# Expert 0's input gathered by matrix products on the core, the low parts of its weights by TensorE, and the token lists moved beside its products

## The chip, the core and the metric

The kernel runs as one program on one core of a Trainium2 chip. The metric is the time of one execution in microseconds (us) on the device: the median of three executions, 196.8 us (196.56 to 196.9). One more execution was profiled; all durations and places below come from it.

## What is computed

The reference is a cross-attention-like mixing followed by a mixture of experts, on 4 batches of 256 tokens of width 256 (1024 tokens):

```python
sim = einsum('bhnd,bhmd->bnm', Q, K) / (sqrt(d) * H)       # Q, K from ctx_512, [4, 256, 256]
threshold = top_k(sim, 76)[0][:, :, -1:]
A = sigmoid(sim) * (sim >= threshold); A = (A + A^T) * 0.5
x = x + (1 - gamma) * layernorm(x) + gamma * A
xf = layernorm(x)                                          # 1024 rows of 256
top_v, top_i = top_k(xf @ router_w.T, 2)                   # 8 experts, 2 for each token
probs = softmax(top_v)
y_e = (silu(xf @ gate_e.T) * (xf @ up_e.T)) @ down_e.T     # gate, up: [688, 256]; down: [256, 688]
x = x + sum over the token's two experts of probs * y_e
```

The reference computes all experts for all tokens; the kernel computes each expert for its own tokens only.

## The kernel before

The work is written out by hand, one instruction stream for each engine, tied by semaphores. Tokens are in 8 tiles of 128, in two groups (g) of 4 tiles.

**Attention, up to about 50 us.** TensorE computes the similarities; VectorE finds each row's threshold (`find_threshold`), then `choose`, which also sums a flag that some row was missed; a product with ones (L417) spreads that flag over the partitions, and VectorE reads it at L1028. `mask` (L910) writes the attention, `symmetrise` on TensorE (L423, L426) adds its transpose, `residual` on VectorE (L918) forms x2 and its statistics, and GpSimd makes the scale of the layer norm (L1254 to L1258). ScalarE meanwhile splits expert 0's weights: L659 writes `w_hi`, the weights rounded to fp32r, a format that TensorE multiplies in one pass. Then it forms the residual's base `xs` (L662).

**Routing.** `turn_sum` transposes x2 (L437), `logits` multiplies by the router (L446), `pick` on VectorE (L931 to L947) takes the two best experts, `ranks` on TensorE (L455 to L462) counts each token's place in its expert, `place` (L967 to L985) turns the place into one-hot tables, and `token_ids` (L472) multiplies them into lists of token numbers in PSUM. VectorE reads the lists (L1056 to L1063) and signals `gather_listed`. The normalised rows xn, with the routing weights, have been stored to a scratch tensor in device memory by SyncE (L353). GpSimd gathers the rows of the first three experts from there by indirect DMA (L1264), three DMAs for each expert (128, 128 and 32 rows; an expert has room for 288 tokens, and rarer overflow is handled by a loop at the end that this input doesn't enter).

**Experts, 8 times.** `x_transpose` turns the gathered rows (L501); ScalarE writes `xt_hi` (L699), VectorE `xt_lo` (L1075), the rest that fp32r dropped. `gate_up` makes gate and up in 6 blocks (L511, L512 with the low weights, L517 with the low input), ScalarE the silu (L704, L707), VectorE the product `hid` (L1083, L1088), and the two split it again (`h_hi` L712, `h_lo` L1097). `down_transposed` (L552) multiplies by the down weights; `y_transpose` (L562) turns the result back, VectorE weighs it (L1113), GpSimd adds it to the output by indirect DMA (L1274). The split of the next expert's weights runs beside: `w_high` on ScalarE (L719), `w_low` on VectorE (L295, L302), in two slots of weights, so that SyncE loads expert e once expert e-2 has been split (L357). For expert 0 the low weights are made by VectorE between the lists and the first products. A block of `gate_up` waits for the `hid` of two blocks earlier, since they share a bank of PSUM.

`keep_clock_up` (L378) issues products of ones that nobody reads; they stand at the end of the attention, before `x_transpose(0)` and in it.

```python
            keep_clock_up(10, GB[1])
            pe.wait_ge(xnt_ready, B)
            pe.wait_ge(lists_ready, 1)
            x_transpose(0)
            keep_clock_up(3, GB[1])
            pe.wait_ge(extras_ready, 1)
            for e in range(E):
```

## Time and profile before

| | |
|---|---|
| median of 3 executions | 196.8 us |
| the profiled execution's own time | 196.49 us |
| its span in the profile | 194.8 us |
| TensorE (PE) busy | 160.2 us, 82% |
| VectorE (DVE) busy | 146.9 us, 75% |
| ScalarE (ACT) busy | 106.5 us, 55% |
| GpSimd (POOL) busy | 84.3 us, 43% |

The span is the time from the first to the last instruction of the profile; 1.69 us of the execution's time lie around it. PE stands for matmuls and PEld for the loads of their stationary operand, which overlap them; a queue's own waits are shown with a q (DVEq). The clock that TensorE was granted is 0.50 (1.2 GHz) or 1.00 (2.4 GHz) of full speed. An instruction's duration contains its pipeline, so that the next one of the same engine starts some 0.1 us before it ends; what a row of several instructions takes is best read from the start of the row behind it.

### The profile page before, as it was taken

The numbers are of one execution on the slowest core, as the hardware profiler recorded it, in microseconds if no ns is written. First come the engines' busy times: TensorE is split into PE (matmuls) and PEld (weight loads), VectorE is DVE, ScalarE is ACT, GpSimd is POOL, SyncE is SP. The second block draws the span as 40 slices with busy tenths as digits, with TensorE's granted clock in tenths as the row PEclk, the third lists the DMA queues.
The fourth block names the chain that finished last, engine by engine and source line by source line (L and its number), as shares of the span: only waits on it lengthen the run. The fifth ranks groups of instructions, "written<-read, shape, count | busy, mean of one in ns | idle before, by whom it ended". The sixth has DMA issues, their size and how long they took to land.

```text
span 194.8 us, 3347 instructions
## 1 busy us (share of the span) xinstructions
PE 160.2 (82%) x1155; PEld 154.2 (79%) x1155; DVE 146.9 (75%) x420; ACT 106.5 (55%) x227; POOL 84.3 (43%) x96
## 2 busy tenths in 40 slices
PE   6940007999639899999999999999999999999930
PEld 5830007899639799999999999999999999999920
DVE  5599999887978489589679679769769859855410
ACT  2076999015630287477477477577577587544100
...
GB/s 96 284 374 361 66 2 0 2 3 108 111 220 53 73 194 319 33 351 105 42 355 170 43 307 223 28 315 226 35 297 243 28 62 17 39 0 59 0 53 0
DMA packets 18498, 25.81 MB, mean 132 GB/s; under 512 B 6832, under 2 KB 12464, under 8 KB 18480
## 3 DMA queue, kind: packets, MB, share of 16 engines
...
## 4 chain that ended last, share of the span: by engine, by line
PE 65%; DVE 21%; issue 3%; POOL 3%; DMA 3%; ACT 0%; ACTq 0%; DVEq 0%; POOLq 0%
PE ps L552 17%; PE ps L511 12%; PE ps L517 12%; PE ps L512 12%; PE ps L501 3%; PE ps L562 2%; POOL out L1274 2%; DVE work L854 2%; DVE work L859 2%; PE ps L382 1%; PE ps L423 1%; DVE stats_sim L794 1%; DMA ctx_sb<-in_ctxT 1%; DVE stats L804 1%; DMA xg<-xn_rows,gather_ids 1%
## 5 line engine op out<-in xcount | busy, mean ns | idle before, releaser
L1274 POOL DMA_INDIRECT out<-y,scatter_ids x24 | 39.5, 1646 | 55.2 <-DVE y L1113 50.1
L511 PE MATMUL ps<-xt_hi,w_hi 128*128 128x288 f32 (+1 forms) x176 | 50.3, 301 | 0.1
L512 PE MATMUL ps<-xt_hi,w_lo 128*128 128x288 f32 (+1 forms) x176 | 49.4, 295 | 0.0
L295 DVE TENSOR_TENSOR w_lo<-raw,w_hi 128x688 fp32r<-128x688 f32 (+2 forms) x48 | 39.9, 849 | 0.2
L517 PE MATMUL ps<-xt_lo,w_hi 128*128 128x288 f32 (+1 forms) x176 | 38.1, 298 | 0.0
L1264 POOL DMA_INDIRECT xg<-xn_rows,gather_ids x24 | 27.7, 1156 | 13.6 <-issue 7.0
L511 PEld LDWEIGHTS ps<-xt_hi,w_hi 128*128 128x128 f32 (+1 forms) x176 | 32.6, 185 | 0.5 <-DVE att L1083 0.4
L512 PEld LDWEIGHTS ps<-xt_hi,w_lo 128*128 128x128 f32 (+1 forms) x176 | 32.8, 187 | 0.0
L719 ACT CAST w_hi<-raw 128x688 fp32r<-128x688 f32 (+1 forms) x42 | 32.5, 791 | 0.2
L378 PE MATMUL ps<-ones_f 128*128 128x128 f32 x84 | 15.6, 357 | 20.0 <-DVEq L1019 18.9
L378 PEld LDWEIGHTS ps<-ones_f 128*128 128x128 f32 x84 | 14.5, 266 | 20.1 <-DVEq L1019 19.0
L517 PEld LDWEIGHTS ps<-xt_lo,w_hi 128*128 128x128 f32 (+1 forms) x176 | 28.0, 186 | 0.2 <-DVE xt_lo L1075 0.2
L552 PE MATMUL ps<-h_hi,w_hi 128*128 128x288 f32 (+1 forms) x84 | 25.2, 305 | 0.0
L707 ACT ACTIVATE att<-ps 128x288 f32<-128x288 f32 (+1 forms) x40 | 16.4, 411 | 15.1 <-PE ps L517 14.5
L552 PE MATMUL ps<-h_lo,w_hi 128*128 128x288 f32 (+1 forms) x84 | 24.6, 296 | 0.0
L1088 DVE TENSOR_TENSOR att<-att,ps 128x288 f32<-128x288 f32 (+1 forms) x40 | 17.9, 447 | 8.0 <-PE ps L517 7.8
L712 ACT CAST h_hi<-att 128x288 fp32r<-128x288 f32 (+2 forms) x48 | 20.6, 429 | 5.7 <-DVE att L1088 5.1
L1097 DVE TENSOR_TENSOR h_lo<-att,h_hi 128x288 fp32r<-128x288 f32 (+2 forms) x48 | 21.6, 449 | 0.2
L552 PE MATMUL ps<-h_hi,w_lo 128*128 128x288 f32 (+1 forms) x70 | 20.7, 296 | 0.0
L552 PEld LDWEIGHTS ps<-h_hi,w_hi 128*128 128x128 f32 (+1 forms) x84 | 15.8, 188 | 0.3
L552 PEld LDWEIGHTS ps<-h_lo,w_hi 128*128 128x128 f32 (+1 forms) x84 | 15.8, 189 | 0.0
L1083 DVE TENSOR_TENSOR att<-att,ps 64x288 f32<-64x288 f32 x8 | 3.7, 457 | 15.2 <-ACT att L704 15.2
...
## 6 DMA issues: line engine op xcount, KB each, us to landing
...
```

Of the source, the lines that this page charges most:

```text
L295: return ns.tensor_tensor(w_lo[slot][:, c0:c1], raw[slot][:, c0:c1], w_hi[slot][:, c0:c1].bitcast(F32), ALU.subtract)
L378: nc.tensor.matmul(ps[:, bank, 0:P], ones_f[:], ones_f[:], start=True, stop=True)
L511: nc.tensor.matmul(out, w_hi[s][:, c:c + width], xt_hi[:, k, :], start=(k == 0), stop=False)
L512: nc.tensor.matmul(out, w_lo[s][:, c:c + width], xt_hi[:, k, :], start=False, stop=False)
L517: last = nc.tensor.matmul(out, w_hi[s][:, c:c + width], xt_lo[:, k, :], start=False, stop=(k == KC - 1))
L552: last = nc.tensor.matmul(ps[:, YT[k], 0:CAP], w[e % 2][0:rows, c + k * P:c + (k + 1) * P], h[:, i * CAP:(i + 1) * CAP], start=(i == 0 and ...
L712: nc.scalar.copy(h_hi[rows, i * CAP:(i + 1) * CAP], hid[i % 3][rows, :]).then_inc(h_hi_ready, 1)
L719: nc.scalar.copy(piece(w_hi[e % 2], i), piece(raw[e % 2], i)).then_inc(w_hi_ready, 1)
L1088: nc.vector.tensor_tensor(hid[i % 3][rows, :], silu[i % 2][rows, :], ps[rows, UB[i % 2], 0:CAP], ALU.mult)\
L1097: nc.vector.tensor_tensor(h_lo[rows, at], hid[i % 3][rows, :], h_hi[rows, at].bitcast(F32), ALU.subtract)\
L1264: pool.indirect_dma_start(out=xg[e % XG_SLOTS][t][:], out_offset=None, in_=scratch, in_offset=bass.IndirectOffsetOnAxis(ap=gather_ids[0:ro ...
L1274: pool.indirect_dma_start(out=out_rows, in_=y[e % 2][t][:], in_offset=None, out_offset=bass.IndirectOffsetOnAxis(ap=scatter_ids[0:rows, c: ...
```

## The change

- **Low weights of expert 0.** TensorE makes them: for each of 8 chunks of up to 512 columns, the identity times the raw weights (fp32) minus the identity times `w_hi` (fp32r) in PSUM, and one smaller piece for the last down rows; ScalarE copies each chunk out, between its other work. The product that spreads the missed flag stands between chunks 6 and 7. `symmetrise(0)` waits for the last copy.
- **Input of expert 0.** Instead of gather, transposes and split: ScalarE writes xn a second time, rounded to fp32r (`xn_hi`), VectorE the rest (`xn_lo`) and a one-hot matrix of slots for each tile (`first_slots`), and 32 products of 288 columns (`columns`) give `xt_hi` and `xt_lo` in PSUM directly.
- **Lists.** `ranks(1)` comes ahead of them; the one-hot tables have a copy for each group; `one_hots` and `token_ids` stand between expert 0's blocks. GpSimd gathers expert 1's rows first.
- **Expert 0 on VectorE.** `hid` has 5 buffers in place of 3; expert 1's low weights come in one piece behind expert 0's last `h_low`. `down_transposed(0)` is cut before its last two blocks, with `x_transpose(1)` between.
- **Loads.** Expert 2's weights are loaded as soon as expert 0's are split, ahead of the stores of x2 and xn on SyncE's queue.
- All `keep_clock_up` but the one at the start are gone. The count of overflowing experts is made during expert 1.

```diff
+LOW_CHUNKS = [(c, min(c + 512, REST_AT)) for c in range(0, REST_AT, 512)]
+LOW_BANKS = [3, 0, 1, 2, 4, 5, 3, 0, 1]
...
+XNT, LOG, IDS, MISSED = [4, 5], [6, 7], 4, 7
+COLS_HI, COLS_LO = [4, 5], [2, 3]
...
+HIDS = 5
...
+        xn_hi, xn_lo = (w[1][:, 0:NT * H].rearrange("p (j h) -> p j h", h=H) for w in (w_hi, w_lo))
+        slot_hot = [w[1][:, NT * H:NT * H + TPG * CAP].rearrange("p (r s) -> p r s", s=CAP) for w in (w_hi, w_lo)]
...
-        hid = [att_room[:, (2 + i) * CAP:(3 + i) * CAP] for i in range(3)]
+        hid = [att_room[:, (2 + i) * CAP:(3 + i) * CAP] for i in range(HIDS)]
...
             load_expert(0)
             load_expert(1)
+            sp.wait_ge(w_lo_ready, NP)
+            load_expert(2)
             for g in range(NG):
...
-            sp.wait_ge(gathered[0][2], 16)
-            for e in range(2, E):
+            for e in range(3, E):
...
-            pe.wait_ge(searched, 1)
-            keep_clock_up(11, XNT[0])
-            pe.wait_ge(missed_ready, 1)
-            nc.tensor.matmul(ps[:, IDS, 0:1], ones_f[:], missed_sum[:], start=True, stop=True).then_inc(missed_done, 1)
+            def sum_missed():
+
+                pe.wait_ge(missed_ready, 1)
+                nc.tensor.matmul(ps[:, MISSED, 0:1], ones_f[:], missed_sum[:], start=True, stop=True).then_inc(missed_done, 1)
+
+            def low_parts():
+
+                pe.wait_ge(raw_loaded[0], 16 * LOADS)
+                pe.wait_ge(minus_ready, 1)
+                pe.wait_ge(sim_copied, B)
+                pe.wait_ge(signs_counted, TPB * len(passes))
+                for n, (c0, c1) in enumerate(LOW_CHUNKS):
+                    if n == 7:
+                        sum_missed()
+                    if n >= 6:
+                        pe.wait_ge(low_read, n - 5)
+                    out = ps[:, LOW_BANKS[n], 0:c1 - c0]
+                    nc.tensor.matmul(out, ident[:], raw[0][:, c0:c1], start=True, stop=False)
+                    pe.wait_ge(w_hi_ready, 1 + max(i for i in range(NP) if PIECES[i][0] < c1))
+                    nc.tensor.matmul(out, minus_ident[:], w_hi[0][:, c0:c1], start=False, stop=True).then_inc(low_done, 1)
+                pe.wait_ge(low_read, 3)
+                out, rest = ps[0:REST, LOW_BANKS[-1], 0:H], slice(REST_AT, W_COLS)
+                nc.tensor.matmul(out, ident[0:REST, 0:REST], raw[0][0:REST, rest], start=True, stop=False)
+                nc.tensor.matmul(out, minus_ident[0:REST, 0:REST], w_hi[0][0:REST, rest], start=False, stop=True)\
+                  .then_inc(low_done, 1)
+
+            low_parts()
...
+            def columns(g, part):
+
+                banks, rows, ready, done = ((COLS_HI, xn_hi, xn_hi_ready, columns_hi),
+                                            (COLS_LO, xn_lo, xn_lo_ready, columns_lo))[part]
+                for r in range(TPG):
+                    j = g * TPG + r
+                    pe.wait_ge(slots_ready, j + 1)
+                    pe.wait_ge(ready, j + 1)
+                    for k in range(KC):
+                        last = nc.tensor.matmul(ps[:, banks[k], 0:CAP], rows[:, j, k * P:(k + 1) * P],
+                                                slot_hot[g][:, r, :], start=(j == 0), stop=(j == NT - 1))
+                if g == NG - 1:
+                    last.then_inc(done, 1)
...
-            keep_clock_up(10, XNT[0])
+            pe.wait_ge(low_read, len(LOW_BANKS))
             symmetrise(0)
...
             logits(2)
             logits(3)
+            columns(0, 0)
+            ranks(1)
+            columns(0, 1)
+            columns(1, 0)
+            columns(1, 1)
             pe.wait_ge(missed_seen, 1)
-            token_ids(0)
-            ranks(1)
-            token_ids(1)
...
-            keep_clock_up(10, GB[1])
-            pe.wait_ge(xnt_ready, B)
-            pe.wait_ge(lists_ready, 1)
-            x_transpose(0)
-            keep_clock_up(3, GB[1])
-            pe.wait_ge(extras_ready, 1)
-            for e in range(E):
+            gate_up(0, 0)
+            gate_up(0, 1)
+            gate_up(0, 2)
+            token_ids(0)
+            gate_up(0, 3)
+            token_ids(1)
+            gate_up(0, 4)
+            gate_up(0, 5)
+            pe.wait_ge(lists_ready, 2)
+            down_transposed(0, range(NB - 2))
+            pe.wait_ge(x_ready, 1)
+            x_transpose(1)
+            down_transposed(0, range(NB - 2, NB))
+            for e in range(1, E):
                 for i in range(NB):
                     gate_up(e, i)
-                    if e and i == (0 if e == E - 1 else 2):
+                    if i == (0 if e == E - 1 else 2):
                         y_transpose(e - 1)
                 if e < E - 1:
-                    if e:
-                        pe.wait_ge(y_ready, len(TILE_ROWS) * e)
-                    else:
-                        pe.wait_ge(x_ready, 1)
+                    pe.wait_ge(y_ready, len(TILE_ROWS) * e)
                     x_transpose(e + 1)
-                    down_transposed(e)
+                    down_transposed(e, range(NB))
...
+            act.wait_ge(const_ready, 1)
+            nc.scalar.activation(minus_ident[:], ident[:], ACT.Copy, scale=-1.0).then_inc(minus_ready, 1)
...
+            def low_part(n):
+                act.wait_ge(low_done, n + 1)
+                c0, c1 = LOW_CHUNKS[n]
+                nc.scalar.copy(w_lo[0][:, c0:c1], ps[:, LOW_BANKS[n], 0:c1 - c0]).then_inc(low_read, 1)
+
+            low_part(0)
+            low_part(1)
             act.wait_ge(ln1_ready, 2)
             for j in range(NT):
+                if j in (2, 4, 5, 6, 7):
+                    low_part({2: 2, 4: 3, 5: 4, 6: 5, 7: 6}[j])
                 nc.scalar.activation(xs[:, j, :], xs[:, j, :], ACT.Identity, scale=ln_scale[:, j:j + 1],
                                      bias=ln_bias[:, j:j + 1]).then_inc(base_ready, 1)
+
+            low_part(7)
+            act.wait_ge(low_done, len(LOW_BANKS))
+            nc.scalar.copy(w_hi[0][0:REST, REST_AT:W_COLS], ps[0:REST, LOW_BANKS[-1], 0:H]).then_inc(low_read, 1)
+            act.wait_ge(low_read, len(LOW_BANKS))
+            act.sem_inc(w_lo_ready, NP)
...
+            def normalise_high(b):
+                act.wait_ge(ln2_ready, b + 1)
+                for j in range(b * TPB, (b + 1) * TPB):
+                    nc.scalar.activation(xn_hi[:, j, :], x2[:, j, :], ACT.Identity, scale=rstd2[:, j:j + 1],
+                                         bias=nmr2[:, j:j + 1]).then_inc(xn_hi_ready, 1)
...
             probabilities(0)
+            normalise_high(0)
             sum_turned(2)
+            normalise_high(1)
             sum_turned(3)
+            normalise_high(2)
             normalise(2)
+            normalise_high(3)
...
+                if e == 0:
+                    act.wait_ge(columns_hi, 1)
+                    nc.scalar.copy(xt_hi[:], ps[:, COLS_HI[0]:COLS_HI[1] + 1, 0:CAP]).then_inc(x_hi_ready, 1)
+                    return
+                act.wait_ge(x_transposed, e)
...
+                    if e == 1:
+                        act.wait_ge(columns_lo, 1)
...
+                if e == 0:
+                    dve.wait_ge(columns_lo, 1)
+                    nc.vector.tensor_copy(xt_lo[:], ps[:, COLS_LO[0]:COLS_LO[1] + 1, 0:CAP]).then_inc(x_ready, 1)
...
+            def first_slots(g):
+
+                dve.wait_ge(rank_done, g + 1)
+                j = slice(g * TPG, (g + 1) * TPG)
+                ranks_of = ps[:, LOG[g], RANK_AT:RANK_AT + TPG * E].rearrange("p (r e) -> p r e", e=E)
+                step(nc.vector.scalar_tensor_tensor(slot_of[:, j], ranks_of[:, :, 0], 1.0, picked[:, j, 0],
+                                                    ALU.add, ALU.mult))
+                for r in range(TPG):
+                    nc.vector.tensor_scalar(slot_hot[g][:, r, :], iota_slot[:], slot_of[:, g * TPG + r:g * TPG + r + 1],
+                                            None, ALU.is_equal).then_inc(slots_ready, 1)
+
+            def rows_low(g):
+
+                j = slice(g * TPG, (g + 1) * TPG)
+                dve.wait_ge(xn_ready, (g + 1) * TPG)
+                dve.wait_ge(xn_hi_ready, (g + 1) * TPG)
+                nc.vector.tensor_tensor(xn_lo[:, j, :], xn[:, j, 0:H], xn_hi[:, j, :].bitcast(F32), ALU.subtract)\
+                  .then_inc(xn_lo_ready, TPG)
...
             def place(g):
 
                 dve.wait_ge(rank_done, g + 1)
-                if g:
-                    dve.wait_ge(ids_done, g)
...
+            def one_hots(g):
+
                 bl, bh = [P, P, 2 * TPG], [P, E * MAXT, 2 * TPG]
...
-            nc.vector.sem_inc(searched, 1)
...
             pick(0)
             residual(3)
             weights(0)
+            first_slots(0)
+            pick(1)
+            rows_low(0)
+            first_slots(1)
+            rows_low(1)
+            weights(1)
             place(0)
-            pick(1)
-            weights(1)
+            x_lo(0)
             place(1)
+            hidden(0, 0)
+            one_hots(0)
+            hidden(0, 1)
+            one_hots(1)
+            hidden(0, 2)
+            h_low(0, 0)
...
             nc.vector.tensor_copy(gather_ids[:, 0:E * MAXT], idm[:]).then_inc(gather_listed, 1)
+            nc.vector.tensor_copy(counts[:], ps[:, LOG[NG - 1], COUNT_AT:COUNT_AT + E]).then_inc(lists_ready, 1)
...
+                    if e == 0:
+                        dve.wait_ge(gathered[0][t], 16)
...
+            hidden(0, 3)
+            h_low(0, 1)
+            hidden(0, 4)
+            h_low(0, 2)
+            hidden(0, 5)
+            for i in range(3, NB):
+                h_low(0, i)
             for i in range(len(GU_PIECES)):
-                w_low(0, i)
-            x_lo(0)
+                w_low(1, i)
+            x_lo(1)
             for i in range(len(GU_PIECES), NP):
-                w_low(0, i)
-            for e in range(E):
+                w_low(1, i)
+            for e in range(1, E):
...
+                if e < E - 1:
                     weigh_transposed(e - 1)
+                if e == 1:
+                    count_extras()
...
-            for e in range(XG_SLOTS):
+            for e in (1, 0, 2):
                 gather(e)
-            pool.wait_ge(lists_ready, 1)
+            pool.wait_ge(lists_ready, 2)
```

Three places show what moved. First TensorE from the router's sum to the first product of `symmetrise`. `raw` are the weights as loaded, `minus_ident` is minus the identity, `x` is the masked attention. Before:

```order
L410 MATMUL ps<-rw,ones_f 128x8 x2
L378 MATMUL ps<-ones_f 128x128 x11
L417 MATMUL ps<-missed_sum,ones_f 128x1
L378 MATMUL ps<-ones_f 128x128 x10
L423 MATMUL ps<-x,ident 128x256
```

and now, from the seventh chunk on (six chunks like the first pair stand ahead of it):

```order
L447 MATMUL ps<-raw,ident 128x512
L449 MATMUL ps<-w_hi,minus_ident 128x512
L433 MATMUL ps<-missed_sum,ones_f 128x1
L447 MATMUL ps<-raw,ident 128x448
L449 MATMUL ps<-w_hi,minus_ident 128x448
L452 MATMUL ps<-raw,ident 64x256
L453 MATMUL ps<-w_hi,minus_ident 64x256
L462 MATMUL ps<-x,ident 128x256
```

The products of ones around the flag's sum have become the chunks, and the flag's sum now stands behind seven of them.

Second TensorE between the second group's logits and expert 0's first block. Before:

```order
L446 MATMUL ps<-rw_centred,xnT 128x8 x8
L472 MATMUL ps<-id_hi,oh_lo 128x64 x8
L455 MATMUL ps<-picked,ones_h 128x8 x8
L458 MATMUL ps<-picked,earlier 128x32
L462 MATMUL ps<-picked,ones_h 128x32 x4
L462 MATMUL ps<-picked,ones_h 128x24
L462 MATMUL ps<-picked,ones_h 128x16
L462 MATMUL ps<-picked,ones_h 128x8
L472 MATMUL ps<-id_hi,oh_lo 128x64 x8
L378 MATMUL ps<-ones_f 128x128 x10
L501 MATMUL ps<-ident,xg 128x128 x2
```

and now (the rows named `w_hi` and `w_lo` are `columns`: xn and the slots live in slot 1 of the weights):

```order
L485 MATMUL ps<-rw_centred,xnT 128x8 x8
L515 MATMUL ps<-w_hi 128x288 x8
L494 MATMUL ps<-picked,ones_h 128x8 x8
L497 MATMUL ps<-picked,earlier 128x32
L501 MATMUL ps<-picked,ones_h 128x32 x4
L501 MATMUL ps<-picked,ones_h 128x24
L501 MATMUL ps<-picked,ones_h 128x16
L501 MATMUL ps<-picked,ones_h 128x8
L515 MATMUL ps<-w_hi,w_lo 128x288 x8
L515 MATMUL ps<-w_lo,w_hi 128x288 x8
L515 MATMUL ps<-w_lo 128x288 x8
L564 MATMUL ps<-xt_hi,w_hi 128x288
```

The list products are gone from here, and four runs of eight products of 288 columns have come.

Third VectorE from the first group's slots to expert 0's first `hid` (`att` is the room that holds silu and hid). Now:

```order
L1090 TENSOR_SCALAR w_hi<-iota_slot,slot_of 128x288 x4
L1021 MAX lmax<-ps 128x8 x4
L1026 TENSOR_TENSOR diff<-lmax 128x4
L1027 TENSOR_TENSOR diff_scaled<-diff,rstd 128x4
L1029 MAX_INDEX lidx<-lmax,ps 128x8 x4
L1035 TENSOR_TENSOR onehot<-iota_e,lidx 128x64
L1037 TENSOR_TENSOR picked<-onehot 128x32
L1098 TENSOR_TENSOR w_lo<-xn,w_hi 128x1024
L1087 SCALAR_TENSOR_TENSOR slot_of<-ps,picked 128x4
L1090 TENSOR_SCALAR w_lo<-iota_slot,slot_of 128x288 x4
L1098 TENSOR_TENSOR w_lo<-xn,w_hi 128x1024
```

where before `oh_hi`, `oh_lo` and `id_hi` of group 0 stood ahead of the second `pick`, and `weights`, `place` and the tables of group 1 behind it.

## Rows read from the trace of the kernel before

**Rows 1.** The page, busy time, share of the span and instructions of each engine.

```profile
PE 160.2 (82%) x1155; PEld 154.2 (79%) x1155; DVE 146.9 (75%) x420; ACT 106.5 (55%) x227; POOL 84.3 (43%) x96
```

**Rows 2.** Windows: stretch, its us, busy of PE, PEld, DVE, ACT, POOL, clock, DMA.

```profile
81.28:96.16 14.88, 14.88 (x114) 14.67 (x113) 11.89 (x24) 10.05 (x20) 6.93 (x4) 1.00 0.62 166
```

**Rows 3.** Chain of waits in time order, lists to expert 1: start us, us, what.

```profile
57.88 1.18 PE ps L472 x8
...
62.46 2.71 DMA xg<-xn_rows,gather_ids
...
66.28 0.76 DVE xt_lo L1075
...
69.38 0.40 PE ps L511
...
76.72 4.72 PE ps L552 x34
```

**Rows 4.** Timeline of TensorE: start us, us, operation, idle ahead and its releaser.

```profile
30.67 4.78 PE L378 MATMUL ps<-ones_f 128*128 128x128 f32 x22 [18.91 <-DVEq L1019]
38.49 0.70 PE L423 MATMUL ps<-x,ident 128*128 128x256 f32 x2
...
49.90 1.91 PE L446 MATMUL ps<-rw_centred,xnT 128*128 128x8 f32 x16
53.17 1.15 PE L472 MATMUL ps<-id_hi,oh_lo 128*128 128x64 f16 x8 [1.36 <-DVE id_hi L985]
...
67.46 0.30 PE L511 MATMUL ps<-xt_hi,w_hi 128*128 128x288 f32 x1
...
75.88 0.84 PE L501 MATMUL ps<-ident,xg 128*128 128x128 f32 x6
...
81.28 0.30 PE L511 MATMUL ps<-xt_hi,w_hi 128*128 128x288 f32 x1
```

**Rows 5.** Timeline of ScalarE.

```profile
25.98 4.22 ACT L659 ACTIVATE w_hi<-raw 128x688 fp32r<-128x688 f32 x6
30.12 4.03 ACT L662 ACTIVATE xs<-xs,ln_bias,ln_scale 128x256 f32<-128x256 f32 x8
42.74 0.60 ACT L676 ACTIVATE xnT<-ps 128x512 f32<-128x512 f32 x1 [8.60 <-PE ps L437]
```

**Rows 6.** Timeline of VectorE.

```profile
36.64 0.16 DVE L1028 TENSOR_SCALAR missed_any<-ps 128x1 int32<-128x1 f32 x1
...
52.95 0.38 DVE L931 MAX8 lmax<-ps 128x8 f32<-128x8 f32 x4
...
54.70 0.16 DVE L953 TENSOR_SCALAR first_of<-lidx 128x8 f32<-128x8 uint32 x1
...
59.35 0.18 DVE L1061 CAST gather_ids<-idm 128x64 uint32<-128x64 f32 x1
...
60.42 3.27 DVE L295 TENSOR_TENSOR w_lo<-raw,w_hi 128x688 fp32r<-128x688 f32 x4
...
69.35 0.45 DVE L1088 TENSOR_TENSOR att<-att,ps 128x288 f32<-128x288 f32 x1
69.84 0.30 DVE L1095 CAST h_hi<-att 64x288 fp32r<-64x288 f32 x1
```

**Rows 7.** Windows of one microsecond, columns as in rows 2.

```profile
34.00:35.00 1.00, 1.00 (x7) 1.00 (x6) 0.96 (x6) 0.14 (x1) 0.00 (x0) 0.50 0.00 0
35.00:36.00 1.00, 0.81 (x7) 0.62 (x7) 0.75 (x7) 0.00 (x0) 0.00 (x0) 1.00 0.00 0
...
52.00:53.00 1.00, 0.00 (x0) 0.00 (x0) 1.00 (x4) 0.82 (x2) 0.92 (x2) 0.54 1.04 361
...
62.00:63.00 1.00, 1.00 (x8) 0.89 (x8) 1.00 (x3) 0.00 (x0) 0.70 (x2) 0.84 0.33 97
```

**Rows 8.** Timeline of GpSimd, gathers: the first, and one while VectorE was idle.

```profile
59.84 1.07 POOL L1264 DMA_INDIRECT xg<-xn_rows,gather_ids  x1 [6.55 <-DVE gather_ids L1061]
...
65.23 0.95 POOL L1264 DMA_INDIRECT xg<-xn_rows,gather_ids  x1 [0.31 <-issue]
```

122 lines of the change are left out of this document (64 added, 58 removed).

## The prediction

> **What bounds the kernel now.** The page says that TensorE is busy for 82% of the span and VectorE for 75% [rows 1]; an average, so the windows come next. One whole expert, from its first gate product to the next expert's, takes 14.88 us, and TensorE is busy in all 14.88 of them while VectorE needs 11.89 [rows 2]. From the first gate product of expert 1 at 81.28 [rows 4] to the end nothing but TensorE's own work counts, and a change that lets that product start earlier moves the end by as much. So I ask only when it will start. The chain of waits tells what holds it: the last list product (57.88 + 1.18), VectorE's reading of the list, the gather (third DMA landed at 62.46 + 2.71 = 65.17), the transposes, the two halves of the split (66.28 + 0.76), the first block, then a short hold for `hid` until 69.38 [rows 3]. The change takes expert 0 out of that chain.
>
> The sum is made against the profiled execution, 196.49 us; the median of the three shown is 0.31 above it. A difference of 0.2% (0.4 us) is about what a measurement of this kernel can tell from none.
>
> **The start of the attention's second half.** Unit prices of TensorE: 11 fp32 products of 128 columns took 4.78 us at half clock, 0.43 each [rows 4], so 512 columns cost 1.74 at half and 0.87 at full clock. The 34 down products of 288 columns in fp32r took 4.72, 0.139 each at full clock [rows 3]; 512 columns are 0.25 full, 0.49 half. A chunk costs 1.12 or 2.23 us. The first waits for the first piece of `w_hi`: ScalarE began it at 25.98 and needs 0.70 for each of six [rows 5]; the new `minus_ident` ahead of it is an activation of 128 columns. Between 0 and the 0.50 of one with 256 (`xs`, rows 5) I take 0.25. So pieces come from 26.95 to 30.45, and from 26.95 TensorE is never idle. In the trace the clock rose between 34 and 35 to full by 35 [rows 7] after products that ran unbroken from 30.67, 4.3 us; the same 4.3 give 31.3 here. Chunk 0 ends at 27.4, 1 at 29.7, 2 at 31.7, chunks 3 to 6 at full clock at 36.2, the flag's sum at 36.4. VectorE read the flag at 36.64 [rows 6], so that costs nothing. Chunk 7 and the rest end at 37.9. ScalarE is later: 30.45, plus `xs` 4.03 [rows 5], plus eight copies of 512 columns at 0.5 (the xnT copy of 512 lasts 0.60, 0.1 of it under the next [rows 5]) and a short one of 0.3, gives 38.8. `symmetrise(0)` waits for that copy and starts at 38.95 where it started at 38.49 [rows 4]: **plus 0.45**.
>
> **Up to expert 0's first block.** The second logits ended at 49.90 + 1.91 = 51.8 [rows 4]. Add 0.45, and 0.4 because ScalarE's `xn_hi` of batch 1 (two activations, 1.0) stands ahead of its last xnT copy: 52.6. VectorE's second `pick` took 52.95 to 54.70 [rows 6], 1.75; ahead of it stood 2.25 us of `place` and tables, now 0.2 plus four slot operations. For these the rows bound 0.2 (the CAST of 288 columns is 0.30 long) to 0.37 (the two-input one, 0.45) [rows 6]; I take 0.37, the safe end, and `pick` ends at 54.65. Then `xn_lo` of group 0 (1024 columns; 688 took 3.27/4 = 0.82, so 1.2) to 55.85, slots of group 1 to 57.5, `xn_lo` to 58.7, `weights` and `place` to 60.1.
>
> The Trainium skill (VectorE: DVE Perf Modes, Mode 2×_2P) says that an operation with one tensor source in SBUF runs two results per cycle, fp32 too. By it the slots would cost 0.2 and the sum below would be 0.3 smaller, since `pick` then waits for the logits instead.
>
> TensorE has 32 `columns` products, 0.139 each at full clock and 0.28 at half. The clock fell at 52 [rows 7], right behind the logits of 8 columns, with TensorE idle for only 0.2 us; the same run of small products stands there now, so I take half clock from 52. Eight products run from 52.6 to 54.8, `ranks(1)` to 55.6, then `columns(0, 1)` from 55.9, when `xn_lo` is there, to 58.1 and `columns(1, 0)` to 60.2. After 4.3 us of unbroken products, as above, the clock is back at 60.2, and the last eight end at 61.3. VectorE copies `xt_lo` (0.76, rows 3) and the last two products of the first block follow: that block ends at **62.5**, where the second block started at 67.46 before [rows 4].
>
> **Expert 0.** Blocks 1 to 5 took 67.46 to 75.88 [rows 4] with 0.3 of hold in them: 8.1. The 16 list products are now in TensorE's stream; 8 took 1.15 at half clock [rows 4]. At full clock between half of that and all of it, I take 0.8: 1.6 in all. Down products and transposes are 4.72 and 0.7 [rows 3, 4]. One wait is new: `x_transpose(1)` comes straight behind the lists. They end 6.5 us behind the first block, VectorE reads them 0.65 later. Before, the third gather landed 5.65 behind `gather_ids` (59.35 + 0.18 = 59.53, rows 6, to 65.17, rows 3), so now at 12.8, where TensorE arrives at 12.6 with four down blocks done: 0.3. Sum: 62.5 + 8.1 + 1.6 + 5.4 + 0.3 = 77.9 against 81.28: **minus 3.4**.
>
> **Expert 1.** VectorE ends expert 0's last `h_low` 11.6 us behind the first block, four pieces of low weights (3.27, rows 6) take it to 14.9, and TensorE wants them at 15.4: covered by 0.5. Behind come `x_lo` and two more pieces, so the first `hid` of expert 1 is ready at 17.9 + 0.1 where the third block wants it at 17.8, less what waits add: **plus 0.35**, against 0 in that place before (that expert was fully busy, rows 2). VectorE then has 3 us spare in each expert and catches up.
>
> Hidden: GpSimd's `iota_slot` (in its first 6 us, nothing waits for it before 15); the load of expert 2 on SyncE's queue from 39 to 44, ahead of stores whose data come at 43 and 51, the first needed only by the scatters; ScalarE's second xn, beside `pick`; the count of overflows, in VectorE's slack. If the load's issue were not covered, the store of xn would be late, but the gather asks for it only at 69.
>
> Total: minus 3.05, 193.4 for the profiled execution and **193.7 as a median**. Each step's bounds: the clock never low there, first block at 61.2 (minus 1.3), list products at 0.6 (minus 0.4): 192.0. The clock up only in expert 0's second block: plus 0.6 for `columns(1, 1)` and the first block at half, and 0.8 for half of the next: 195.1.
>
> **Rivals.**
> *The clock stays low in the low parts.* Their products have a wait between the first and the second piece of each chunk, unlike the ones in rows 4; if that keeps the clock down, each of the six chunks 1 to 6 costs 2.23: the flag's sum comes at 41, the last copy at 44.5, and `symmetrise(0)` starts 6.1 us late in place of 0.45. That is slower than before: 199.4. It decides the sign if the clock is not up by about 39, when three more chunks have cost 1.1 each. Against it: when the clock is low TensorE is behind `w_hi`, so no wait is left. A milder form, up one or two chunks late, gives 195.
>
> *The gather of expert 1 is late.* VectorE runs `h_low` and low weights while GpSimd prepares three DMAs for a transpose that TensorE already waits for. If each were held for one VectorE operation of 0.45 it would land 1.1 to 1.4 late: 194.9. The Trainium skill (SBUF — State Buffer, Who interferes with whom) states such a hold, for a VectorE operation with two inputs in SBUF against a GpSimd one that reads SBUF. By the trace it is not seen: a gather issued beside the low weights took 1.07, one beside an idle VectorE 0.95 [rows 8], 0.12 apart.
>
> *The columns gain nothing over the gather.* If TensorE or VectorE needs 3 us more for them than I count, the order of expert 0 keeps only what the gather cost: 196.6, no change. Nothing in the rows asks for it.
>
> **Chances.** The forecast with its bounds of clock and lists, 192.0 to 195.1: 0.80. Low parts a chunk or two late, 195: 0.05. Gather late, 194.9: 0.05. No gain: 0.04. Low parts cold throughout, 199.4: 0.04. Something not seen, either side: 0.02. The range, 192.0 to 195.3, leaves out some of the edges. Faster by over 0.2% 0.92, within it 0.03, slower 0.05.
>
> **What would show it.** `symmetrise(0)` at 38.9; clock full from about 31.3 and again from about 60; first block of expert 0 done near 62.5, first gate product of expert 1 near 77.9; a hold under half a microsecond at its third block, and 14.88 us for each expert behind it. Wrong if `symmetrise(0)` comes after 40, if the clock is low beyond 63, or if TensorE waits over 1 us ahead of `x_transpose(1)`.

## The result, and the profile after the change

The changed kernel takes 196.47 us (median of 20 executions, 195.07 to 198.32); the kernel before, on the same chip, takes 197.20 (20 executions, 196.51 to 198.13). The ratio is 0.9954, with a 95% interval of 0.9933 to 0.9975. So it is faster, by 0.9 us by the ratio, where 3.1 were forecast, and its median lies outside the range of 192.0 to 195.3. The profiled execution took 195.71 us with a span of 194.0. The ratios here and below leave out executions over 1.5% above the fastest of their kernel; medians and ranges hold them all.

The page of the changed kernel, busy times (compare rows 1):

```profile
PE 165.8 (85%) x1132; PEld 153.2 (79%) x1132; DVE 146.7 (76%) x425; ACT 114.8 (59%) x245; POOL 88.7 (46%) x97
```

Its timeline of TensorE, at the places of rows 4 and at every wait that is new (start us, us, operation, idle ahead and its releaser):

```profile
38.47 0.70 PE L462 MATMUL ps<-x,ident 128*128 128x256 f32 x2 [0.46 <-ACT w_hi L736]
...
61.67 0.30 PE L564 MATMUL ps<-xt_hi,w_hi 128*128 128x288 f32 x1
...
64.88 1.17 PE L525 MATMUL ps<-id_hi,oh_lo 128*128 128x64 f16 x8
...
75.48 0.31 PE L556 MATMUL ps<-ident,xg 32*128 32x32 f32 x2 [0.24 <-DMA xg<-xn_rows,gather_ids]
...
77.40 0.29 PE L564 MATMUL ps<-xt_hi,w_hi 128*128 128x288 f32 x1
...
87.10 0.39 PE L564 MATMUL ps<-xt_hi,w_hi 128*112 128x288 f32 x1 [1.66 <-DVE att L1070]
...
89.37 0.41 PE L556 MATMUL ps<-ident,xg 128*128 128x128 f32 x2 [0.43 <-DMA xg<-xn_rows,gather_ids]
90.21 0.68 PE L556 MATMUL ps<-ident,xg 128*128 128x128 f32 x4 [0.43 <-DMA xg<-xn_rows,gather_ids]
...
95.44 0.29 PE L564 MATMUL ps<-xt_hi,w_hi 128*128 128x288 f32 x1
```

Its windows, answering to rows 7 and 2:

```profile
31.00:32.00 1.00, 1.00 (x5) 0.47 (x3) 1.00 (x6) 1.00 (x3) 0.00 (x0) 0.90 0.00 0
...
52.00:53.00 1.00, 1.00 (x5) 1.00 (x6) 0.57 (x6) 1.00 (x3) 0.91 (x3) 0.50 1.03 356
...
58.00:59.00 1.00, 1.00 (x8) 1.00 (x7) 0.86 (x6) 0.00 (x0) 0.00 (x0) 0.75 0.00 0
...
95.44:110.31 14.87, 14.87 (x114) 14.66 (x113) 11.89 (x24) 10.04 (x20) 9.24 (x7) 1.00 0.67 186
```

The reader is to see a gain and its loss. Expert 1's first gate product came at 77.40, 3.88 us before its old place at 81.28 [rows 4]. Expert 2's came at 95.44, only 0.72 before the old 96.16 [rows 2], and expert 2 took 14.87 us, as ever. So 3.2 us were lost inside expert 1: it took 18.04 us in place of 14.88. The three waits from 87.10 to 90.21 are 2.52 of them; the rest lies about the restarts behind them (a first product of 0.39 where one takes 0.13 in the stream).

What TensorE waited for stands in the chain of waits (start us, us, what), which now runs through GpSimd. The issues between are in the timeline of GpSimd (compare rows 8):

```profile
69.31 0.29 issue
69.59 1.07 POOL xg L1401
...
83.11 0.30 issue
83.42 6.75 DMA xg<-xn_rows,gather_ids
90.21 0.68 PE ps L556 x4
90.89 4.72 PE ps L605 x34
```

```profile
70.97 1.07 POOL L1401 DMA_INDIRECT xg<-xn_rows,gather_ids  x1 [0.30 <-issue]
72.35 1.62 POOL L1401 DMA_INDIRECT xg<-xn_rows,gather_ids  x1 [0.30 <-issue]
74.28 3.27 POOL L1401 DMA_INDIRECT xg<-xn_rows,gather_ids  x1 [0.30 <-issue]
77.85 2.15 POOL L1401 DMA_INDIRECT xg<-xn_rows,gather_ids  x1 [0.30 <-issue]
80.30 0.87 POOL L1401 DMA_INDIRECT xg<-xn_rows,gather_ids  x1 [0.30 <-issue]
81.47 1.64 POOL L1401 DMA_INDIRECT xg<-xn_rows,gather_ids  x1 [0.30 <-issue]
```

And this is what VectorE did meanwhile:

```profile
73.49 3.22 DVE L310 TENSOR_TENSOR w_lo<-raw,w_hi 128x688 fp32r<-128x688 f32 x4
76.63 0.75 DVE L1057 TENSOR_TENSOR xt_lo<-ps,xt_hi 128x576 fp32r<-128x576 f32 x1
77.30 1.55 DVE L310 TENSOR_TENSOR w_lo<-raw,w_hi 128x768 fp32r<-128x768 f32 x2
78.77 0.41 DVE L317 TENSOR_TENSOR w_hi<-raw,w_hi 64x256 fp32r<-64x256 f32 x1
...
85.63 0.47 DVE L1238 TENSOR_SCALAR y<-ps,xg 32x256 f32<-32x256 f32 x1 [1.60 <-DMA xg<-xn_rows,gather_ids]
...
86.59 0.45 DVE L1070 TENSOR_TENSOR att<-att,ps 128x288 f32<-128x288 f32 x1
```

The gathers go in the order of experts 1, 0, 2, three tiles each. Five of the nine took 0.87 to 1.07 us; the third, the fourth, the fifth and the seventh took 1.62, 3.27, 2.15 and 1.64. The fourth ended at 77.55, 0.84 behind the end of a run of four operations with both inputs in SBUF (73.49 + 3.22; the next, at 76.63, reads PSUM for one of them). The fifth ended at 80.00, 0.82 behind the last of the next such run (78.77 + 0.41). So each looks like a gather that was held to the end of the run and then took its usual 0.9. The third does not: it ended at 73.97, while three `h_low` with two inputs and the first pieces of the low weights followed each other without a gap from 72.38 to 76.71.

The rows of expert 0's last tile were issued by 81.17 and came at 85.63; the second tile of expert 2, for which TensorE waited last, was issued from 83.42 and landed 6.75 us behind that start. VectorE waited 1.60 us for expert 0's rows, to weigh its result, with the `hid` of expert 1's fourth block queued behind, and TensorE ran out of work at its sixth.

Three theories came out of this: **T1**, the issues are held by VectorE's two-input operations; **T2**, the landings are late because of expert 3's weight load, issued from 79.2 us (before, SyncE's queue waited for expert 0's last gather ahead of the loads of experts 2 and 3); **T3**, the weighing stands too early in VectorE's order.

### The profile page after: what moved, and what is told of

Read it like the earlier page. It is cut to its first block, busy times and chain, and to the rows that moved or that the text cites. A ratio compares the mean times of both kernels' runs of the same rounds, so it can differ in the third digit from the quotient of the medians.

```text
span 194.0 us, 3347 instructions
## 1 busy us (share of the span) xinstructions
PE 165.8 (85%) x1132; PEld 153.2 (79%) x1132; DVE 146.7 (76%) x425; ACT 114.8 (59%) x245; POOL 88.7 (46%) x97
## 4 chain that ended last, share of the span: by engine, by line
PE 67%; POOL 8%; DVE 8%; DMA 5%; ACT 5%; issue 4%; ACTq 0%; POOLq 0%; DVEq 0%
PE ps L605 15%; PE ps L570 10%; PE ps L564 10%; PE ps L565 10%; POOL xg L1401 6%; PE ps L447 4%; DMA xg<-xn_rows,gather_ids 3%; PE ps L515 2%; PE ps L616 2%; PE ps L556 2%; POOL out L1411 2%; PE ps L462 2%; PE ps L465 2%; PE ps L485 2%; PE ps L398 1%
## 5 line engine op out<-in xcount | busy, mean ns | idle before, releaser
L1411 POOL DMA_INDIRECT out<-y,scatter_ids x24 | 40.5, 1688 | 40.7 <-DVE y L1238 32.6
L1401 POOL DMA_INDIRECT xg<-xn_rows,gather_ids x24 | 30.6, 1274 | 23.2 <-DVE gather_ids L1212 16.2
L310 DVE TENSOR_TENSOR w_lo<-raw,w_hi 128x688 fp32r<-128x688 f32 (+2 forms) x42 | 34.8, 849 | 0.2
L447 PE MATMUL ps<-raw,ident 128*128 128x512 f32 (+1 forms) x16 | 10.9, 768 | 11.0 <-ACT minus_ident L709 11.0
L1238 DVE TENSOR_SCALAR y<-ps,xg 128x256 f32<-128x256 f32 (+1 forms) x24 | 10.4, 473 | 5.5 <-PE ps L628 3.8
```

The lines of the kernel that those rows point to most:

```text
L310: return ns.tensor_tensor(w_lo[slot][:, c0:c1], raw[slot][:, c0:c1], w_hi[slot][:, c0:c1].bitcast(F32), ALU.subtract)
L447: nc.tensor.matmul(out, ident[:], raw[0][:, c0:c1], start=True, stop=False)
L1401: pool.indirect_dma_start(out=xg[e % XG_SLOTS][t][:], out_offset=None, in_=scratch, in_offset=bass.IndirectOffsetOnAxis(ap=gather_ids[0:ro ...
L1411: pool.indirect_dma_start(out=out_rows, in_=y[e % 2][t][:], in_offset=None, out_offset=bass.IndirectOffsetOnAxis(ap=scatter_ids[0:rows, c: ...
```

## The experiments

Each kernel was timed beside the kernel before on the same chip. Profiled executions differ in their start: `symmetrise(0)`, behind code that is the same in all of these kernels, began between 38.46 and 40.64 us. So I also give the distance from it, **S**, to the first gate product of experts 1 and 2. For the changed kernel these are 77.40 - 38.47 = 38.93 and 56.97.

**e1, expert 3's load held until expert 2's rows have landed (T2).**

```
+            sp.wait_ge(gathered[2][2], 16)
             for e in range(3, E):
```

> Expert 3's weight load waits until the rows of expert 2 have landed; nothing else is changed. The theories on the 2.5 us lost between 77.4 and 92 us of the changed kernel: T1, GpSimd's issues of the gathers are held by VectorE's run of low weights for expert 1 (73.5 to 79.2 us); T2, the gathered rows land late because expert 3's load shares the DMA engines with them; T3, the place of the weighing of expert 0's result on VectorE, ahead of the hidden of the fourth block, turns a late gather into a hold of TensorE. By T2 the third tile of expert 0 lands less than 3 us behind its issue (it took 4.5 us), the wait of 1.66 us at the sixth block of expert 1 shrinks below 0.5 us, those of 0.43 us at expert 2's tiles go, and the time falls by 1.5 to 2.3 us. By T1 the issues still end at 81.2 us for that tile and at 85.5 us for the last, and at most the landing shortens by what the other gathers leave: 0 to 0.7 us. T3 alone says no change.

Measured: 199.38 us (197.92 to 200.61), ratio 1.0105 [1.0066, 1.0144], slower than the changed kernel where a gain was expected. Expert 2 began at S + 53.87, 3.1 us earlier than in the changed kernel, and all three waits of expert 1 were gone, with the fourth gather still 3.27 long. The landing times of the gathers say why; the view is that of the tile `xg` up to 92 us, its line of times from the start of the issue to the landing, first of the changed kernel and then of e1 (where the fourth gather is not among them: its issue alone is longer than the greatest time shown):

```profile
DMA to landing us min/median/max: 2.9/5.7/7.8
```

```profile
DMA to landing us min/median/max: 2.4/2.9/3.2
```

These times contain the holds. But the ninth gather of the changed kernel, issued in 0.87 us, still took 5.83, and none of the eight in e1 more than 3.2. Before the change it was 2.3/2.8/5.8, and there the two late ones, 4.70 and 5.81, were those issued behind the start of expert 2's load at 68.91. So T2 holds for the landings. But the load, now issued at 87.1 in place of 79.2, came late for expert 2: ScalarE waited for it to split it, with the silu of expert 2's second block queued behind.

```profile
100.61 0.77 ACT L811 CAST w_hi<-raw 128x688 fp32r<-128x688 f32 x1 [5.79 <-DMA raw<-in_down_rest]
```

```profile
102.29 0.61 PE L565 MATMUL ps<-xt_hi,w_hi 128*128 128x288 f32 x1 [4.03 <-DVE att L1071]
```

TensorE waited 4.03 us, and the clock stood at 0.50 from 101 to 107.8. My expectation had the mechanism and missed that the load has little slack. The trace of e1 shows one thing more. VectorE's run is the same, and yet the fifth gather, 2.15 in the changed kernel, took 1.26; in e3 it took 1.37:

```profile
78.89 1.26 POOL L1402 DMA_INDIRECT xg<-xn_rows,gather_ids  x1 [0.30 <-issue]
```

**e2, the same work on VectorE with one input from SBUF (T1).**

```
+        spare = sb("spare", [P, NP], F32)
...
-                last = split_low(nc.vector, e % 2, i)
+                if e == 1:
+                    c0, c1 = PIECES[i][0], min(PIECES[i][0] + PIECES[i][1], W_COLS - H)
+                    last = nc.vector.tensor_scalar(w_lo[1][:, c0:c1], raw[1][:, c0:c1], 0.0, None, ALU.mult, ALU.add,
+                                                   accum_out=spare[:, i:i + 1])
+                else:
+                    last = split_low(nc.vector, e % 2, i)
```

> Expert 1's low weights are replaced by a product with zero of one tensor that is read from SBUF, of about the same duration (0.8 us a piece) at the same places, so VectorE is as busy as before but has one input and not two. Left out: expert 1's low weights, which become zeros. By T1 (a GpSimd issue is held while VectorE runs operations with two inputs in SBUF back to back) all nine issues take 0.87 to 1.2 us, the last ends at about 79.5 us (85.54), the wait at the sixth block goes, and the time falls by 1.7 to 2.6 us. By T2 the issues may be short, but the landings behind the start of expert 3's load (79 us) stay late and the gain is below 1 us. A rival to T1, that the issues are long for some other reason (the descriptors' count, a full queue), says the issues stay as they are: 1.62, 3.27 and 2.15 us, and no change of time.

Measured: 193.05 us (192.61 to 195.14, four executions), ratio 0.9816 [0.9766, 0.9867]: 3.4 us less than the changed kernel by the medians, more than I expected, and 2.6 between the two profiled executions. The fourth to seventh gathers:

```profile
74.62 0.96 POOL L1407 DMA_INDIRECT xg<-xn_rows,gather_ids  x1 [0.31 <-issue]
75.88 0.95 POOL L1407 DMA_INDIRECT xg<-xn_rows,gather_ids  x1 [0.30 <-issue]
77.13 0.87 POOL L1407 DMA_INDIRECT xg<-xn_rows,gather_ids  x1 [0.30 <-issue]
78.30 0.95 POOL L1407 DMA_INDIRECT xg<-xn_rows,gather_ids  x1 [0.30 <-issue]
```

VectorE was as busy, in pieces of 0.86 us, and none of these was held. The fifth, at 75.88, and the seventh, at 78.30, began in the middle of a piece (75.42 to 76.28 and 77.75 to 78.71), so the short reading of the accumulator between the pieces is not what let them in. That shows T1 in its kind: what held these gathers is the second input in SBUF, not a busy VectorE. The last issue ended at 81.7, later than the 79.5 that I expected, the waits of expert 1 were gone, and expert 2 began at S + 53.93. The third gather kept its 1.62 us, beside three `h_low` with two inputs, which e2 left alone. A "yes" for T1 and for T2 is no contradiction: without the holds expert 0's last tile is issued by 78.0, ahead of the load at 79.68, and lands at 80.7. The last two of expert 2 still took 4.73 and 5.33 to land, but landed by 86.1, before TensorE wanted them.

That a hold lasts as long as the run, as the fourth gather suggests, is not the rule. The trace of the kernel before has two gathers that began inside the run of four two-input pieces that lasts from 60.42 to 63.69 [rows 6]:

```profile
61.21 0.94 POOL L1264 DMA_INDIRECT xg<-xn_rows,gather_ids  x1 [0.30 <-issue]
62.46 1.20 POOL L1264 DMA_INDIRECT xg<-xn_rows,gather_ids  x1 [0.30 <-issue]
```

One was not held and the other by some 0.3 at most. With the 1.62 of the third gather and the 1.26 and 1.37 of the fifth in e1 and e3, all of which ended before the run beside them did, this says that a gather beside two-input operations may be let in between two of them or kept out until the last. What decides is not shown.

**e3, the weighing behind expert 1's last hidden (T3).**

```
                 h_low(e, 1)
-                if e < E - 1:
+                if 1 < e < E - 1:
                     weigh_transposed(e - 1)
-                if e == 1:
-                    count_extras()
...
                 hidden(e, 5)
+                if e == 1:
+                    weigh_transposed(0)
+                    count_extras()
```

> The weighing of expert 0's result and the count of extra tiles are moved on VectorE from ahead of the fourth block's hidden of expert 1 to behind its last hidden. By T3 the wait of 1.66 us at the sixth block goes, nothing else of TensorE waits longer than before, and the time falls by 1.0 to 1.7 us. By T1 and T2 alone the gathers of expert 2 are as late as before and its transposes keep their 0.86 us; a gain beyond 1.7 us would speak against T3's account. A rival: the wait comes back at the transposes of expert 2, since they write the banks that the weighing reads: then the gain is under 0.5 us.

Measured: 200.17 us (198.23 to 200.87), ratio 1.0154 [1.0122, 1.0185], 3.7 slower than the changed kernel. The wait came back at the transposes of expert 2, as the rival said, and it cost far more than it lasts. TensorE's timeline and the windows of e3 (columns as in rows 2):

```profile
89.37 1.57 PE L556 MATMUL ps<-ident,xg 128*128 128x128 f32 x6 [1.81 <-DVE y L1238]
```

```profile
88.00:89.00 1.00, 0.00 (x0) 0.00 (x0) 1.00 (x4) 0.43 (x1) 0.00 (x0) 1.00 1.01 340
...
90.00:91.00 1.00, 0.99 (x5) 0.53 (x5) 1.00 (x3) 0.02 (x1) 0.00 (x0) 0.50 0.04 11
...
94.00:96.00 2.00, 2.00 (x10) 2.00 (x10) 0.27 (x1) 0.00 (x0) 1.69 (x2) 0.50 0.71 75
96.00:98.00 2.00, 2.00 (x16) 2.00 (x15) 0.00 (x0) 0.00 (x0) 1.70 (x2) 0.87 0.84 292
```

The granted clock fell to 0.50 for 6.8 us (89.7 to 96.5), in which TensorE was busy almost throughout: an estimated 3.4 us more. In this profile, of the fastest of its executions, expert 2 began at S + 59.21, 2.2 later than in the changed kernel. In the changed kernel, with 1.66 us of idle in one place and 0.43 twice after it, the clock stayed at 1.00. T3 alone is not the cure: where a late gather is waited for can be moved, and this place is the worse one.

**e4, expert 1's low weights spread over VectorE's idle time (T1 made into a version).** The definition of `w_low` moves up, unchanged.

```
...
             h_low(0, 0)
+            w_low(1, 0)
+            w_low(1, 1)
             dve.wait_ge(ids_done, NG)
...
             h_low(0, 2)
+            w_low(1, 2)
             hidden(0, 5)
...
-            for i in range(len(GU_PIECES)):
-                w_low(1, i)
+            w_low(1, 3)
             x_lo(1)
```

> Expert 1's low weights are taken apart: two pieces ahead of the wait for the ids, one ahead of the sixth hidden of expert 0, one behind its last low part, two where they were. By T1 the first two pieces lie ahead of the gathers and hold none, so the run of operations with two inputs is shorter by 1.6 us or more and the last issue ends 1 to 3 us earlier than 85.54; the time falls by 0.5 to 2 us, unless ids_done is handled later than 69.1 us by the added pieces. By T2 no change beyond 0.3 us, as the load of expert 3 starts no later. By T3 the wait at the sixth block shrinks by as much as the third tile of expert 0 lands earlier.

Measured: 193.99 us (192.48 to 194.64), ratio 0.9832 [0.9797, 0.9867]: 2.5 us faster than the changed kernel with the same work, somewhat more than the 2 that I had allowed. The fourth to sixth issues took 0.96, 0.94 and 0.87; the seventh, begun at 78.12 inside the run that is still whole, took 1.06; the last ended at 81.6, and expert 2 began at S + 53.71, with no wait in expert 1.

**e5, products in the routing stage's idle time, on top of e4.**

```
             ranks(0)
+            keep_clock_up(2, 0)
             turn_sum(3)
             logits(2)
+            keep_clock_up(1, 0)
             logits(3)
             columns(0, 0)
             ranks(1)
+            keep_clock_up(2, 0)
             columns(0, 1)
```

> The kernel with expert 1's low weights spread, and five fp32 products of 128 columns more in TensorE's idle time of the routing stage (two behind the ranks of group 0, one between the last two logits, two ahead of the second group of columns). In the kernel with the low weights spread the clock was at 0.50 from 52 to 58.6 us and TensorE idle for 0.40, 0.22 and 0.62 us in those places. Theory: the idle time lets the clock fall; then it stays at 1.00 for most of 52 to 58.6, the columns take 0.14 us each in place of 0.28, the first block of expert 0 ends 1.0 to 1.4 us earlier and the time falls to 192.6 to 193.2 us, against 193.99. Rival: the logits' products of 8 columns let it fall whatever stands between them; then the clock falls at 52 us as before and the time is 194.0 to 194.3.

Measured: 192.46 us (191.68 to 193.48), ratio 0.9760 [0.9724, 0.9796], **the fastest of all**. The clock stayed at 1.00 in every window from 50 to 61, and eight columns took 1.3 us in place of 2.3:

```profile
57.00:58.00 1.00, 1.00 (x10) 1.00 (x9) 1.00 (x2) 0.14 (x1) 0.00 (x0) 1.00 0.07 16
```

Expert 1 began at S + 37.58, 1.3 earlier than in e4 (38.87). The forecast of 1.0 to 1.4 for that step holds; the median gained 1.5 and lies 0.14 below the expected 192.6 to 193.2.

**e6, the changed kernel with a short one-input operation behind each piece of the run.**

```
+        spare = sb("spare", [P, NP], F32)
...
                 w_low(1, i)
+                nc.vector.tensor_scalar(spare[:, i:i + 1], raw[1][:, 0:1], 1.0, None, ALU.mult)
```

> The changed kernel with a one-column operation (one input in SBUF, about 0.1 us) behind each of the four pieces of low weights for expert 1 that run ahead of its x_lo. By the theory that GpSimd's issue is held until VectorE's run of two-input operations is broken, a hold now lasts one piece at most: the fourth gather takes 1.0 to 1.9 us in place of 3.27, the last issue ends at 83.5 to 84.5 in place of 85.54, and the wait of TensorE at the sixth block of expert 1 (1.66 us) shrinks to 0 to 0.6. Time 194.0 to 195.5 against 196.47. A rival, that a hold ends only with a pause of VectorE or with an operation that does not read SBUF, says the fourth gather takes 3.4 us or more and the time is 196.4 to 196.9.

Measured: 195.77 us (193.55 to 196.60), ratio 0.9905 [0.9870, 0.9941], 0.27 above the expected 194.0 to 195.5. Three of its gathers, the fourth and the fifth beside the broken run and the seventh beside one that is still whole (three operations, 78.27 to 80.15):

```profile
75.00 0.96 POOL L1403 DMA_INDIRECT xg<-xn_rows,gather_ids  x1 [0.30 <-issue]
76.27 1.33 POOL L1403 DMA_INDIRECT xg<-xn_rows,gather_ids  x1 [0.30 <-issue]
...
79.08 1.90 POOL L1403 DMA_INDIRECT xg<-xn_rows,gather_ids  x1 [0.30 <-issue]
```

The fourth began together with the first short operation (75.01) and was not held; the fifth began inside a piece and ended 0.91 behind the start of the next short one, at 76.70. So one operation of 0.15 us between two of 0.87 let the gathers in, with VectorE as busy as before. (By the rows of the kernel before, a gather can be let in without it; here, with it, none waited beyond its piece.) In the profile TensorE waited only 0.23 us in expert 1 for a late tile, and expert 2 began at S + 54.24. The median gained less (0.7 us) than this profile (193.86 us); what the slower executions waited for is not seen.

**e7, e3 with TensorE's wait filled.**

```
                 if e < E - 1:
+                    if e == 1:
+                        pe.wait_ge(h_ready, nth(1, 4))
+                        keep_clock_up(6, GB[0])
                     pe.wait_ge(y_ready, len(TILE_ROWS) * e)
```

> The kernel in which the weighing of expert 0's result stands behind the last hidden of expert 1 (200.17 us), with six fp32 products of 128 columns added in TensorE's wait ahead of the transposes of expert 2 (it lasted 1.81 us). Theory: that kernel lost 3.9 us through the clock, which stood at 0.50 from 89.8 to 97.5 us behind the wait; with the wait filled the clock stays at 1.00 and the time falls to 196.0 to 196.6 us. Rival: the loss comes from the order of VectorE's work itself; then the clock rows change but the time stays above 199.

Measured: 197.04 us (195.75 to 198.43), ratio 0.9998 [0.9969, 1.0027]. That is 3.1 us less than e3 by six products more. The clock was 1.00 from 60.2 on, where in e3 it had fallen at 89.7 (the expectation has that fall up to 97.5; the windows of e3 give 96.5). Expert 2 began at S + 56.94 in place of 59.21. The medians miss my range by 0.4; in the profile a wait of 1.36 us for expert 2's rows was left behind the products. So of e3's loss the clock was 3 us, and e3 without it is still no faster than the changed kernel (0.6 slower by the medians).

**e8, gathers in the order of experts 0, 1, 2, on top of e4.**

```
-            for e in (1, 0, 2):
+            for e in range(XG_SLOTS):
```

> The kernel with the low weights spread, its gathers issued in the order of experts 0, 1, 2 in place of 1, 0, 2. Three issues of 1.25 us more stand ahead of the rows of expert 1, so TensorE waits 3.7 to 4.0 us ahead of or within the transposes of expert 1 (it waited 0.24), and by the theory of the clock (a wait of 1.81 us took it down) the clock falls to 0.50 behind that for 4 to 8 us, 2 to 4 us more: 199.5 to 202 us. If only the wait counts: 197.5 to 198.2. The weighing of expert 0's result is earlier by as much, which is worth nothing.

Measured: 198.34 us (198.03 to 200.46), ratio 1.0080 [1.0046, 1.0113]. TensorE waited 2.45, 0.74 and 0.32 us, 3.51 in sum, within the transposes of expert 1, and the clock was at 0.50 from 79.9 to 83.3:

```profile
77.87 0.41 PE L556 MATMUL ps<-ident,xg 128*128 128x128 f32 x2 [2.45 <-DMA xg<-xn_rows,gather_ids]
```

Expert 1 began 5.07 us later behind S than in e4: 3.27 of waits, and up to 1.7 for 3.4 us at half clock. The medians are 4.35 apart. The clock cost less than I expected: 198.34 lies between my two ranges. The order that the change chose is worth those 4 us.

**e9, the products of e5 in the changed kernel.** The diff is that of e5.

> The changed kernel with the five fp32 products in the routing stage, and expert 1's low weights left in one run on VectorE. In the kernel with the low weights spread they brought the first block of expert 0 0.8 to 1.0 us earlier and 1.5 us of the median. Theory that the wait for the rows of expert 0 and 2 bounds the changed kernel: TensorE reaches expert 1 0.8 us earlier, but the low weights lie at the same distance from the gathers, so the last issue moves by no more than 0.8 us and the start of expert 3's load too; everything shifts by 0.8 and no more: 195.5 to 196.0 us against 196.47, and the fourth issue takes 3.0 to 3.4 us again. If the 1.5 us are wholly the clock's, 194.9 to 195.2.

Measured: 195.79 us (194.80 to 197.83), ratio 0.9934 [0.9909, 0.9960]: 0.7 less than the changed kernel, in the range of the first theory. The fourth gather took 3.28 us, and the waits in expert 1 were 1.44, 0.32 and 0.54. Expert 1 began at S + 37.59, 1.34 earlier, expert 2 at S + 55.42, 1.55 earlier; in these two profiles the whole gain is kept, in the medians only half, and their ranges overlap. Removing the clock's fall does not remove the waits.

**e10, expert 3's load held only for expert 0's rows.**

```
+            sp.wait_ge(gathered[0][2], 16)
             for e in range(3, E):
```

> The changed kernel with expert 3's load held only until the third tile of expert 0 has landed. By the theory that the load's traffic makes the landing late (it took 4.46 us for that tile, against 3.6 at most where the load came at 87.1 us), the issues stay 3.27 and about 1.3 to 2.2 us long, VectorE's wait for that tile (1.60 us) falls below 0.8 us, the load starts at 83.5 to 85 us, 4 to 6 later, and TensorE waits less than 1 us for it in expert 2 in place of 4.03: 195.5 to 196.5 us. If the landing is late for the issues alone, VectorE's wait stays at 1.3 to 1.6 us and the time is 196.5 to 198.

Measured: 198.23 us median, above both of my ranges, in two groups: five executions at 194.40 to 196.19, the others at 197.5 to 201.0; the ratio of the first group is 0.9897 [0.9866, 0.9928]. The wait put in is the one that the change had taken out of SyncE's queue. In the profile, one of the second group (what the five faster ones did is not seen), the wait for expert 0's rows was gone with the issues still 3.28 and 2.15 long, but the load, issued at 85.13, met the gathers of expert 2:

```profile
93.32 0.42 PE L557 MATMUL ps<-ident,xg 32*128 32x32 f32 x2 [2.83 <-DMA xg<-xn_rows,gather_ids]
```

The clock fell to 0.50 at 92.2, during that wait, for 6.8 us. So in this execution too the landing was late where the load was under way, now for expert 2's tiles. I had looked for the cost at the load's own user and found it at the neighbour.

**e11, the first three of e5's products, on top of e4.** The edit is shown against e5.

```
             ranks(1)
-            keep_clock_up(2, 0)
             columns(0, 1)
```

> The kernel with the low weights spread and only the first three of the five fp32 products (two behind the ranks of group 0, one between the last two logits). With five the clock stayed at 1.00; TensorE's idle time of 0.78 us ahead of the ranks of group 1 stays, and the one of 0.6 us behind them is open again. If the fall at 52 us is the work of the idle time ahead of it, the clock stays at 1.00 from 52 to at least 55 us, and the time is 192.4 to 193.2; if the idle time of 54 to 56 us counts too, the clock falls there instead and the time is 193.3 to 194.2.

Measured: 193.44 us (192.61 to 194.29), ratio 0.9824 [0.9792, 0.9856], the second of the two cases. The clock was 1.00 until 55 and fell to 0.54 in the window 55 to 56, behind TensorE's idle time around the ranks of group 1; expert 1 began at S + 38.74, 0.13 earlier than in e4. By these places nearly all of e5's gain needs the last two products as well; the medians (four executions here) give e11 0.55 of e5's 1.53.

## Why the prediction was wrong, step by step

**The start of the second half: a term too large by 0.45.** `symmetrise(0)` came at 38.47, not 38.95. The clock was full from 31.3, as forecast (0.90 in the window from 31 to 32), and ScalarE's last copy was indeed what TensorE waited for, 0.46 us. The flag's sum cost nothing.

**Up to expert 0's first block: 61.67, forecast 62.5.** The slot operations took 0.28 each (the second four began at 55.56, the next operation at 56.68) in place of the 0.37 that I chose as the safe end, and the start was 0.48 earlier. So `pick` did not wait for the slots, as the sum had it, but 0.39 for the logits. The rule of the Trainium skill named in the prediction (VectorE: DVE Perf Modes, Mode 2×_2P) was put at 0.2 there; the measurement lies between. The clock fell where it was expected, but was full by 58.5 and not 60.2: that was 2.9 us behind the start of `columns(0, 1)` at 55.60, so the 4.3 us of unbroken products, which had fitted the first rise, did not carry over to the second.

**Up to the end of expert 0: minus 3.88, forecast minus 3.4.** A list run cost 0.93 from block to block (64.88 to 65.81) where I took 0.8, and the wait at `x_transpose(1)` was 0.24 for 0.3. Expert 0 behind its first block took 15.73 (61.67 to 77.40) where the terms give 15.4. So the forecast of 77.9 was 0.5 too late, a term of 0.8 too large ahead of one of 0.3 too small.

**Expert 1: the step that failed.** The step put plus 0.35 on a hold at expert 1's third block and nothing behind it: "VectorE then has 3 us spare in each expert and catches up". The hold at the third block did not come, and three waits that the sum has at nothing came behind it: expert 1 took 18.04 us, 3.16 more than 14.88. The text counted the gathers of one expert and stopped. But expert 0's rows are still gathered, for the weights of its slots, and `weigh_transposed(0)` waits for them on VectorE in front of TensorE's work. Expert 2's rows, for which the transposes behind expert 1's blocks wait, were not followed either. The change lets TensorE reach that place 3.88 us earlier, while the list is written 9.75 us later (69.10 against 59.35 [rows 6]) and nine issues of 1.25 us follow. Without holds the last of them ends at 81.6 (e4), and that is in time; with them it ended at 85.54, and the landings came later still.

**The rival that had the mechanism.** The late gather was on record as a rival, with 0.05 and 194.9 us, for the three gathers of expert 1. I set the hold aside because a gather beside low weights took 1.07 and one beside an idle VectorE 0.95 [rows 8]. That row proves little: that gather began at 59.84, and the four pieces of low weights only at 60.42 [rows 6]. But the rows behind it, 0.94 and 1.20 inside the run (shown at e2), would have said much the same, a hold of 0.3 at most. So nothing in the trace of the kernel before showed a hold of the size that came, and what was missing is the reason to think that a gather fares the same each time. The Trainium skill (SBUF — State Buffer, Who interferes with whom) says that a VectorE instruction with two SBUF inputs contends with a GpSimd instruction that reads SBUF. The runs agree with it: 3.27 us in the changed kernel, 0.96 in e2. They agree too with what it says of one input outside the two-port modes, that it does not contend: 0.95 beside such a piece in e2. So the rival was right in kind and wrong in its place: TensorE waited only 0.24 for expert 1's own gathers (1.07, 1.07, 1.62), and those behind them paid. Its 194.9 priced another place.

**Hidden items.** That expert 2's load is hidden held: it was issued from 38.49 and the last piece had landed by 49.2. What I did not list is what the later loads meet. Before, expert 3's load was issued at 80.64, when all nine gathers had landed (the last at 76.11); now it is issued at 79.20, with six gathers still to land, and the change takes out of SyncE's queue the wait that would have kept it behind expert 0's rows. By e1, where the fourth gather was held as long, that load's traffic lifts the median landing from 2.9 to 5.7 us. Putting the wait back (e10) gave 194.4 to 196.2 in five of thirteen executions and 197.5 or more in the others.

**What is shown and what is not.** Either cure removes the waits of expert 1 (e1, e2), so both causes are needed together: held issues push the gathers into the load's traffic. The shares can't be divided further, since one without the other costs nothing at expert 1. Not shown is why a gather beside two-input operations is held for 3.27 us in one place and not at all in another. Moving the weighing does not help (e3, e7). With the run taken apart and nothing else, e4 is 3.2 us faster than the kernel before, next to the 3.1 that were forecast of the change itself. That closeness is in part luck: between the profiled executions e4 gains 3.7 us (192.78 against 196.49), and the terms ahead of expert 1 were 0.5 off; e5, the best version, is 4.7 us faster. Left open are the spread of e6's executions and why the clock stayed up behind 1.66 us of idle in the changed kernel.
